# Last expert layer: tiles scattered to token order with the tokens' numbers, then loaded, added and stored in four pieces

**Profile.** One profiled execution on the slowest core, in us unless ns is written; L12 is line 12 of the kernel. 1 busy time (PEld: TensorE's weight loads), 2 busy tenths in 40 slices (PEclk: granted clock), 3 DMA queues, 4 the chain that ended last, 5 costly groups with the idle time before them and its releaser, 6 DMA issues.

```text
span 1139.5 us, 17315 instructions
## 1 busy us (share of the span) xinstructions
PE 897.6 (79%) x5433; PEld 683.2 (60%) x5434; DVE 561.0 (49%) x1684; ACT 463.9 (41%) x1024; POOL 350.5 (31%) x441
## 2 busy tenths in 40 slices
PE   5989998899895677787779973758994779968770
PEld 4546666754484466664458863548884567854660
DVE  2336657520012677765577770412333788665341
ACT  4755554376643243333146642423331344532220
POOL 5013223055024555232012310361225442105125
PEclk8999999899997799998889996788997698979895
DMA  7725452105745132230000003511111100000112
GB/s 231 231 82 177 142 176 77 38 35 207 261 131 142 33 102 82 72 99 1 0 1 1 1 6 92 192 52 54 57 55 42 27 15 10 1 1 35 56 49 74
DMA packets 90270, 89.40 MB, mean 78 GB/s; under 512 B 10167, under 2 KB 77499, under 8 KB 87739
## 3 DMA queue, kind: packets, MB, share of 16 engines
q1 hardware_dynamic: 76675, 45.94, 13.9%
q0 software_dynamic: 9104, 21.25, 6.0%
q10 hardware_dynamic: 4424, 21.34, 4.9%
HBM read 50.01 MB, written 37.22 MB: 77 GB/s over the span
## 4 chain that ended last, share of the span: by engine, by line
PE 57%; DVE 15%; POOL 7%; ACT 7%; issue 6%; DMA 5%; ACTq 2%; SPq 1%; DVEq 1%; POOLq 0%
PE psum L906 6%; PE psum L893 6%; PE psum L1051 5%; PE psum L1190 5%; PE psum L966 4%; PE psum L922 4%; POOL rows L770 4%; PE psum L1199 4%; PE psum L1038 3%; PE psum L943 2%; PE psum L1323 2%; ACTq L1714 2%; PE psum L1310 2%; PE psum L1026 2%; POOL got L790 2%
## 5 line engine op out<-in xcount | busy, mean ns | idle before, releaser
L701 POOL TENSOR_TENSOR PN<-RA,rs_w 128x616 f32<-128x616 f32 x64 | 80.1, 1254 | 206.0 <-DVE rs_w L1867 205.8
L1397 ACT ACTIVATE RH<-psum 128x384 f32<-128x384 f32 (+6 forms) x236 | 103.2, 477 | 91.6 <-PE psum L1038 42.1
L770 POOL DMA_INDIRECT rows<-XN,to_row x80 | 77.0, 963 | 127.8 <-DVE texp L2032 104.3
L922 PE MATMUL psum<-R,xnT 128*128 128x308 f32 x256 | 82.1, 460 | 8.2 <-DVE RA L1860 5.7
L1051 PE MATMUL psum<-RH,R 128*72 128x128 f32 x640 | 83.8, 281 | 0.0
L1866 DVE TENSOR_REDUCE rs<-RA 128x8 f32<-128x616 f32 x64 | 50.4, 787 | 65.3 <-ACT RA L1458 65.3
L893 PE MATMUL psum<-RH,CT 97*128 97x512 f32 (+1 forms) x160 | 77.1, 608 | 5.6 <-ACT RH L1397 2.4
L1397 ACT ACTIVATE R<-psum 128x385 f32<-128x385 f32 (+2 forms) x114 | 59.7, 529 | 49.0 <-issue 19.7
L1190 PE MATMUL psum<-mxT,RH 128*128 128x128 f32 x496 | 71.9, 290 | 7.3 <-DVE RH L2087 2.7
L1051 PEld LDWEIGHTS psum<-RH,R 128*72 128x72 f32 x640 | 76.5, 150 | 0.0
L728 POOL TENSOR_TENSOR R<-v_rows,rowmask 128x320 f32<-128x320 f32 x32 | 23.5, 738 | 167.2 <-PE psum L1051 150.1
(11 more groups left out here) (274 smaller groups left out, 1793.4 us busy)
## 6 DMA issues: line engine op xcount, KB each, us to landing
RP<-u SPq DMA_DIRECT2D x32, 576.0 KB, 4.2
u<-RV ACTq DMA_DIRECT2D x10, 1024.0 KB, 4.2
u<-RM ACTq DMA_DIRECT2D x8, 1024.0 KB, 4.0
RW<-in_L_ffn_w_dram SPq DMA_DIRECT2D x16, 256.0 KB, 3.0
R<-in_L_ffn_experts_w_dram SPq DMA_DIRECT2D x16, 256.0 KB, 3.2
outs<-row_out POOLq DMA_DIRECT2D x62, 64.0 KB, 2.0
rows<-zero_tile POOLq DMA_DIRECT2D x1, 2560.0 KB, 21.7
R<-in_L_ffn_Wl_ND2H_dram SPq DMA_DIRECT2D x1, 2048.0 KB, 9.1
```

The costliest lines, as they stand in the source:

```text
L701: g.tensor_tensor(by_key, z, spread(rs, 2, NK), ALU.mult).then_inc(pn_ready, 1)
L770: g.indirect_dma_start(R.rows[:, :], bass.IndirectOffsetOnAxis(ap=to_row[k][:, t:t + 1], axis=0), XN[:, t * D:(t + 1) * D], None).then_inc ...
L922: last = mm(bank[u][:, 0:QW], xnT[b % 2][:, :], T_all[:, b * KW + u * QW:b * KW + (u + 1) * QW], start=True, stop=True)
L1397: return a(o, i, ACT.Copy)
```

**Old kernel.**

| what | before |
|---|---|
| time, median of 3 runs | 1141.15 us (1140.03 to 1147.83) |
| the profiled execution, its own time | 1141.12 us |
| its span | 1139.5 us |
| mean granted clock of TensorE | 0.896 of full speed |
| busy: PE, DVE, ACT, POOL | 897.6, 561.0, 463.9, 350.5 us |
| last layer's scatter (L770, 16 indirect DMAs) | 1034.48 to 1055.7 us |
| its expert tiles, first transpose to last output copy | 1057.8 to 1108.7 us |
| gathers and adds (L790, L2049) | 1112.3 to 1134.0 us |

**Task.**

```python
def reference(x, ctx_768, ...):                     # x: (16, 128, 128), ctx: (16, 77, 96)
    x = x + _L0_xattn_ref(_layernorm(x), ctx_768, ...)
    x = x + _L0_ffn_ref(_layernorm(x), ...)           # experts, top 2 of 8, capped
    ...                                               # layers 1 and 2 in the same manner
    x = x + _L3_xattn_ref(_layernorm(x, axis=-1), ctx_768, mask_BxS2_bf1, ...)
    x = x + _L3_ffn_ref(_layernorm(x, axis=-1), L3_ffn_Wg_DN, L3_ffn_Wl1_ND2H, L3_ffn_Wl2_NHD)
    return x

# _L3_ffn_ref, the last layer: D = 128, H = 256, N = 8 experts, one of them shared
    s_raw_MN = x_MD @ Wg_DN
    routed = softmax(s_raw_MN[:, :7])
    idx_MK = top_k(routed, 1)                         # one routed expert for each token, gate 1
    for each expert n:
        a, bgate = split(x_MD @ w1_D2H[n], 2)
        y_MD += g_M[n][:, None] * ((silu(bgate) * a) @ w2_HD[n])
```

**Modification.** Rows of the last layer get one more column, the token's number (`ROW` = 129), which is scattered, loaded and copied along with the row. Rows that belong to no token carry numbers of spare rows, written at the program's start. Each finished tile of the last layer is scattered by GpSimd to the rows that its numbers name, in the new DRAM tensor `y`, in place of the store to `outs`. Then SyncE loads `y` in four pieces into `y_in`, VectorE adds a piece at a time to `X`, and SyncE stores a piece at a time. VectorE's expert loop is written out for four tiles in place of two, in both layers that use it, and GpSimd's loop over the last layer's tiles is unrolled. The two small tensors that were loaded into `row_in` at the start have buffers of their own. The normalised tokens of the last layer lie in `xn_ids`, with the number behind each row.

```diff
@@ -315,7 +315,12 @@
 
-        row_in = [sb(f"row_in{i}", [P, D]) for i in range(2)] + [RV[:, i * D:(i + 1) * D] for i in range(2)]
+        ROW = D + 1
+        small_in = [sb(f"small_in{i}", [P, D]) for i in range(2)]
+        row_in = [RV[:, i * ROW:(i + 1) * ROW] for i in range(4)]
+        row_id = [sb(f"row_id{i}", [P, 1], U32) for i in range(2)]
+        xn_ids = R1[:, 9 * 512:9 * 512 + NB * ROW].rearrange("p (t d) -> p t d", d=ROW)
+        y_in = R1[:, 0:NT]
         row_out = [sb(f"row_out{i}", [P, D]) for i in range(2)]
 
         xnT_all = RA[:, 0:NT]
...
@@ -329,11 +334,13 @@
         w2_3 = R1[:, 30 * 512:34 * 512]
 
-        rows_d = [nc.dram_tensor(f"rows{i}", [n + (2 * NT if i == 0 else 0), D], F32, kind="Internal")
+        rows_d = [nc.dram_tensor(f"rows{i}", [n + (2 * NT if i == 0 else 0), ROW if i == 2 else D], F32, kind="Internal")
                   for i, n in enumerate((CAP_ROWS, TILES2 * P, TILES3 * P))]
         outs_d = [nc.dram_tensor(f"outs{i}", [n, D], F32, kind="Internal")
                   for i, n in enumerate((CAP_ROWS, TILES2 * P, TILES3 * P))]
         u_d = [nc.dram_tensor(f"u{i}", [NB * KW, D], F32, kind="Internal") for i in range(2)]
+        y_d = nc.dram_tensor("y", [NT + TILES3 * P, D], F32, kind="Internal")
+        spare_ids = texp_i
         zero_tile = sb("zero_tile", [P, D])
         PN = sb("PN", [P, KW])
 
...
@@ -348,6 +355,8 @@
         for n in ("x ctx wqk0 wvo0 wqk1 wvo1 narrow2 narrow3 rowsof misc b2 mlp1 mlp3").split():
             arrives(n)
         zeroed, xn_kept = sem("zeroed"), sem("xn_kept")
+        ids_ready = sem("ids_ready")
+        y_in_sem = [sem(f"y_in{i}") for i in range(4)]
         filled, emptied = sem("stage_filled"), sem("stage_emptied")
         dve_step = sem("dve_step")
         weights_float = sem("weights_float")
...
@@ -435,6 +444,10 @@
         STORED_END = [RO2.stored0, RO3.stored0, RO3.stored0 + 16 * (TILES3 // 2)]
         COMBINE0 = [0, 2 * NB, 4 * NB]
 
+        def xn(n, t):
+
+            return xn_ids[:, t, 0:D] if n == 3 else XN[:, t * D:(t + 1) * D]
+
         def x_ready(layer, n):
 
             if layer % 2 == 0:
...
@@ -612,7 +625,9 @@
 
                     if r.at or not isinstance(it, int):
                         sp.wait_ge(mT_psum, r.at + 4 * it + s - 3)
-                    sp.dma_start(row_in[s][:, :], R.rows[ds((4 * it + s) * P, P), :]).then_inc(rows_loaded[s], 16)
+                    if R.n == 2 and (not isinstance(it, int) or it > 0):
+                        sp.wait_ge(m2_done, r.at + 4 * it + s - 3)
+                    sp.dma_start(row_in[s][:, 0:ROW if R.n == 2 else D], R.rows[ds((4 * it + s) * P, P), :]).then_inc(rows_loaded[s], 16)
                 for s in range(4):
                     one(0, s)
                 with sp.Fori(1, r.tiles // 4) as it:
...
@@ -629,10 +644,22 @@
                 load_rows(RO3)
 
-            with sp.Fori(0, NB) as b:
-                sp.wait_ge(*x_ready(last_layer - 1, b + 1))
-                sp.dma_start(out.rearrange("b s d -> s b d")[:, ds(b, 1), :].rearrange("s o d -> s (o d)"), X[:, ds(b * D, D)]).then_inc(written, 16)
-            sp.wait_ge(written, 16 * NB)
+            out_rows = out.rearrange("b s d -> s b d")
+            if last_layer < 8:
+                with sp.Fori(0, NB) as b:
+                    sp.wait_ge(*x_ready(last_layer - 1, b + 1))
+                    sp.dma_start(out_rows[:, ds(b, 1), :].rearrange("s o d -> s (o d)"), X[:, ds(b * D, D)]).then_inc(written, 16)
+                sp.wait_ge(written, 16 * NB)
+            else:
+                for s in range(2):
+                    sp.wait_ge(stored[s], STORED_END[2])
+                for q in range(4):
+                    sp.dma_start(y_in[:, q * 512:(q + 1) * 512].rearrange("p (t d) -> p t d", d=D),
+                                 y_d[q * 512:(q + 1) * 512, :].rearrange("(t p) d -> p t d", p=P)).then_inc(y_in_sem[q], 16)
+                for q in range(4):
+                    sp.wait_ge(combined, COMBINE0[2] + q + 1)
+                    sp.dma_start(out_rows[:, 4 * q:4 * q + 4, :], X[:, q * 512:(q + 1) * 512].rearrange("p (t d) -> p t d", d=D)).then_inc(written, 16)
+                sp.wait_ge(written, 16 * 4)
 
...
@@ -683,11 +710,16 @@
             g.tensor_copy(trash[:, :, :], picks).then_inc(const_done, 1)
             c.link(g.memset(zero_tile[:, :], 0.0))
 
+            g.iota(spare_ids[:, 0:TILES3], pattern=[[P, TILES3]], base=NT, channel_multiplier=1).then_inc(ids_ready, 1)
             pool.wait_ge(loaded["x"], 16)
             for i, n in enumerate((CAP_ROWS, TILES2 * P, TILES3 * P)):
-                view = rows_d[i][0:n, :].rearrange("(t p) d -> p t d", p=P)
+                view = rows_d[i][0:n, 0:D].rearrange("(t p) d -> p t d", p=P)
                 z = spread(zero_tile[:, :].rearrange("p (o d) -> p o d", o=1), 1, n // P)
                 pool.dma_start(view, z).then_inc(zeroed, 16)
+            pool.wait_ge(ids_ready, 1)
+            pool.dma_start(rows_d[2][:, D:ROW].rearrange("(t p) o -> p t o", p=P),
+                           spare_ids[:, 0:TILES3].bitcast(F32).rearrange("p (t o) -> p t o", o=1),
+                           allow_slow_non_contiguous=True).then_inc(zeroed, 16)
 
             def pool_attention(L, R=None):
 
...
@@ -763,12 +795,12 @@
 
             def scatter(R):
 
-                pool.wait_ge(zeroed, 16 * 3)
+                pool.wait_ge(zeroed, 16 * 4)
                 pool.wait_ge(routed, R.n + 1)
                 for t in range(NB):
                     for k in range(R.k):
                         g.indirect_dma_start(R.rows[:, :], bass.IndirectOffsetOnAxis(ap=to_row[k][:, t:t + 1], axis=0),
-                                             XN[:, t * D:(t + 1) * D], None).then_inc(scattered, 16)
+                                             xn_ids[:, t, :] if R.n == 2 else XN[:, t * D:(t + 1) * D], None).then_inc(scattered, 16)
                 pool.wait_ge(scattered, R.scatter0 + 16 * NB * R.k)
 
             def gather(R, pair, tile=None):
...
@@ -794,7 +826,15 @@
 
                 def one(it, s):
                     pool.wait_ge(m2_done, r.at + 2 * it + s + 1)
+                    if r.R.n == 2:
+                        g.indirect_dma_start(y_d[:, :], bass.IndirectOffsetOnAxis(ap=row_id[s][:, 0:1], axis=0),
+                                             row_out[s][:, :], None).then_inc(stored[s], 16)
+                        return
                     pool.dma_start(r.R.outs[ds((2 * it + s) * P, P), :], row_out[s][:, :]).then_inc(stored[s], 16)
+                if r.R.n == 2:
+                    for i in range(r.tiles):
+                        one(i // 2, i % 2)
+                    return
                 with pool.Fori(0, r.tiles // 2) as it:
                     one(it, 0)
                     one(it, 1)
...
@@ -827,10 +867,10 @@
             if last_layer >= 7:
                 narrow_body(ATT[3], RT[1])
             if last_layer >= 8:
+                g.iota(xn_ids.bitcast(I32)[:, :, D:ROW], pattern=[[P, NB], [0, 1]], base=0, channel_multiplier=1).then_inc(ids_ready, 1)
+                pool.wait_ge(ids_ready, 2)
                 scatter(RT[2])
                 store_rows(RO3)
-                for pair in range(NB // 2):
-                    gather(RT[2], pair)
 
...
@@ -1922,7 +1962,7 @@
                     c.link(tt(all_t[:, :], all_t[:, :], all_ve[:, :], ALU.mult))
                     c.link(stt(all_r[:, :], all_t[:, :], 1.5, all_r[:, :], ALU.add, ALU.mult))
                 for t in range(NB):
-                    ts(XN[:, t * D:(t + 1) * D], X[:, t * D:(t + 1) * D], all_mv[:, t, 0:1], all_r[:, t:t + 1],
+                    ts(xn(n, t), X[:, t * D:(t + 1) * D], all_mv[:, t, 0:1], all_r[:, t:t + 1],
                        ALU.subtract, ALU.mult).then_inc(xn_kept, 1)
 
             def route(R, at):
...
@@ -2042,11 +2082,10 @@
 
             def combine_last():
 
-                for t in range(NB):
-                    s = t % 4
-                    dve.wait_ge(gathered[s], 16 * ((2 * NB + t) // 4 + 1))
-                    xb = X[:, t * D:(t + 1) * D]
-                    tt(xb, got[s][:, :], xb, ALU.add).then_inc(combined, 1)
+                for q in range(4):
+                    dve.wait_ge(y_in_sem[q], 16)
+                    xb = X[:, q * 512:(q + 1) * 512]
+                    tt(xb, y_in[:, q * 512:(q + 1) * 512], xb, ALU.add).then_inc(combined, 1)
 
             def dve_shared(S, then=None):
                 def multiply(g):
...
@@ -2094,14 +2133,16 @@
                     tt(hidT[s][:, 0:nj, :], bank[s][:, 0:w].rearrange("p (j t) -> p j t", j=nj),
                        gate[s][:, 0:w].rearrange("p (j t) -> p j t", j=nj), ALU.mult).then_inc(hT_ready, 1)
 
-                def finish(it, s):
+                def finish(it, s, slot):
                     i = 2 * it + s
                     dve.wait_ge(m2_psum, r.at + i + 1)
                     if not isinstance(it, int) or it > 0:
```

(33 more changed lines are left out.)

**Outcome.** The edit saved 0.7% of the run time.

Over nine runs each the kernel went from 1144.86 us (1139.9 to 1151.08) to 1134.66 us (1131.5 to 1140.83). The ratio is 0.993, 95% interval 0.9905 to 0.9956. On 1144.86 us that is 8.0 us less (5.0 to 10.9), where 13.65 us less was forecast. The direction was right; the size was not.

The account below looks back on a forecast made before the run. The prediction saw the end bound by a serial path of sixteen gathers paced by GpSimd, not by bytes. It summed 1141.15 - 16 (tail) + 2 (expert loop) to about 1127.5 us, range 1121 to 1135.

Parts of the forecast that it names:

- a tail that gains 16 us: Serial path after the last expert tile: scatter, four loads and wide adds replace sixteen gathers and adds; about 16 us gained.
- a last loop that gives 2 us back: Last layer's 22 expert tiles: one more one-column VectorE copy each, 3.4 us in all, of which 2 us charged.
- this unrolling: Expert loop: unrolled further, with part of the new copy falling into waits, so 2 us charged of 3.4 us.
- the new copy: VectorE in the last layer's expert loop: one more copy of one column per tile, 0.154 us each.
- The four loads: Tail: SyncE loads 1 MB in four pieces, 4.2 us plus 0.5 us of issue, last piece there near 1116.5 us.
- the row that was used: Profile row behind the tail's load estimate: a 1 MB transfer of such rows landed in 4.2 us.
- 5.5 + 0.7 us: After the last add: 5.5 us of output store and program end before, plus 0.7 us estimated for a four times larger store.
- The scatter's round trip: Last layer's expert loop: 0.28 + 0.7 + 2.2 us, claimed to fit into two tile periods of 4.6 us.
- The late refill of the row buffers: Last layer's 22 tiles: with the longer store path, might stretch each by 0.8 us, giving about 1143 us; strongest opposing case.
- The 4-byte writes at the start: Program start: the many small writes were charged with nothing.

**Why the prediction was right in direction and wrong in size.**

The forecast was 13.65 us less, from a tail that gains 16 us and a last loop that gives 2 us back (that sum is 1127.15 us, put down as 1127.5 us). The kernel got 8.0 us faster (ratio 0.993, 0.9905 to 0.9956, so 5.0 to 10.9 us).

**The main cause.** The change also writes out VectorE's loop over the 40 expert tiles of the layer before, four tiles in place of two. The prediction named this unrolling only as something that softens the cost of the new copy in the last layer, and gave the layer before no term at all. That is the step that failed. With VectorE's expert loop written out alone (in both layers, as in the change), the kernel before became slower: 1152.45 us against 1142.14 us, ratio 1.0078 (1.0032 to 1.0123), 8.9 us more. Its trace has 4.9 and 3.0 us of loss right behind the 40 tiles and 0.5 us in the last layer's tiles. With the whole change but the loop over the 40 tiles rolled again, the kernel took 1128.48 us against 1141.71 us, ratio 0.9885 (0.9852 to 0.9918), 13.1 us less; all four of its times (at most 1131.21 us) lie below all nine of the change (at least 1131.5 us). That this comes close to the 13.65 us that the sum without such a term gave is in part luck: the tail gave some 3 us more than it was credited with, and about as much was lost elsewhere, as told below.

**How it loses.** The loop itself got faster: 111.8 us in place of 114.5 us for the 40 tiles in the profiled pair. Behind it the attention of the last layer took 139.6 us in place of 135.0 us with the same 864 matmuls, and the router's stretch (from the last normalisation to the router's scores) 14.8 us in place of 11.8 us with the same 48. That is a net loss of 4.8 us. Busy times of VectorE, ScalarE and GpSimd stayed within 0.4 us; the granted clock of TensorE fell from 0.85 to 0.81 and from 0.67 to 0.56. A router matmul took 361 ns at the median in place of 256 ns. In the record of the granted clock the low level, half of full speed, holds for 52.5 us of the attention and 13.2 us of the router's stretch, in place of 40.1 and 7.7 us. It shows over the other executions too: the mean granted clock was 0.886 to 0.897 in the nine of the change and 0.897 to 0.900 in the four with the loop over the 40 tiles rolled again.

When 3.3 us of useless copies were added behind the unrolled loop, these stretches went back to 135.3 and 11.8 us at 0.85 and 0.67 in the one execution that was profiled, with the unrolled code still there. So the code of the loop is not what makes them slow; how long after the start of the 40 tiles they come is the likely cause. This is argued and not shown outright. That execution was the fastest of ten, and over all ten the time was 2.7 us above the kernel before (0.8 us less to 6.2 us more) where unrolling alone cost 8.9 us (3.7 to 14.0), and these intervals overlap. That the clock is the carrier is read from the traces and the granted clocks; no run held the clock still.

The Trainium skill, page "TensorE: Matmul & The Clock Gate", section "Part 1: The HAM clock gate", says that the chip's schedule for setting the level runs free of the kernel, so that the same kernel meets the low level at different places. At the start of the kernel the traces agree: the same 32 matmuls, begun 13.1 to 13.6 us into the execution, took 2.67 us in three of seven traces and 4.3 to 4.9 us in four, whichever edits the kernel had. Behind the 40 tiles pure chance fits less well: the three traces with the shortened tiles and no delay each lost the same 3.0 us in the router's stretch, the four others none. With one trace for each kernel, what ties the level to the work there stays open.

**The tail: right, a little small.** Forecast 16 us, measured 18.8 us, from 31.1 us to 12.2 us between the start of the last output copy and the end; the new tail alone, put on the kernel before, brought 19.2 us (ratio 0.9832, 0.9783 to 0.9882). Two terms were off and cancelled in part. The four loads took from 1124.61 to 1130.56 us, 6.0 us, where 4.2 us and 0.5 us of issue were charged; the row that was used has one transfer of 1 MB and here four DMAs of 256 KB follow each other. The stretch from the last add to the end was forecast at 5.5 + 0.7 us, the 0.7 us without a row behind it, and took 2.7 us. Before, SyncE issued sixteen output stores, the last seven of them in 7.77 us of its queue, until 1134.49 us, half a microsecond past the last add; now there are four, issued until 1131.68 us. From the last issue to the end it was 5.0 us then and is 2.3 us now; no run shows why.

**The loop of the last layer: right.** It was charged with 2 us; from the first transpose to the start of the last output copy it went from 50.7 to 53.4 us, 2.7 us more. The new copy took 145 ns, near the 154 ns that were charged. The scatter's round trip was to fit into two tile periods, and it did: the wait for a free output buffer was 2.2 us in all. The late refill of the row buffers, named as the way to the other side, cost a few waits (5.1 us of TensorE's idle time ended by a row load, against 5.7 us before), not 0.8 us a tile; the whole stretch grew by 0.12 us a tile.

**The 4-byte writes at the start: open.** They were charged with nothing. The write of the spare numbers landed 30.8 us after its issue, behind the zeroing. In the profiled pair the 40 tiles began 5.6 us later after the change, which is more than the net 4.8 us of the unrolled loop, so from this pair alone it would be a rival for the main cause. Over seven traces it is not steady: the 40 tiles began at 763.9, 764.0 and 759.9 us in the three with row numbers and spare numbers, and at 755.2 to 760.4 us in the four without them. In the pair, 3.8 of the 5.6 us are there already at the first normalisation over all 16 tiles (93.4 and 97.2 us), behind the first matmuls, whose speed differed from trace to trace with any edit. Between the kernel before with the new tail alone (19.2 us less) and the whole change with the long loop rolled (13.1 us less) lie 6.1 us. Of these the traces show 2.9 us in the last layer's tiles (53.6 against 50.7); the rest wasn't isolated, and the two intervals overlap (0.9783 to 0.9882 and 0.9852 to 0.9918).

**What to carry to other kernels.**

Look for every place where a helper that the change edits is called; a loop shared by two layers changes both, and the term for the other one belongs in the sum. Where TensorE's granted clock moves between its two levels in the stretches behind an edit, a gain of 3 us may end as a net loss, as it did here with the unrolling alone (4.5 us in its trace, 8.9 us with an interval of 3.7 to 14.0 in the times), so such an edit is timed by itself before it rides along with another. One trace of a kernel is one draw: compare its time with the other executions before a reading rests on it. A serial row of small gathers on GpSimd with small adds behind it (16 of each here) is worth replacing: loading 1 MB in four pieces and adding 512 columns at a time took 18.8 us off the end of this kernel.

**What the runs showed of the hardware.**

- Useless work was not seen to add to the time: with the unrolled loop alone the kernel stood at a ratio of 1.0078 to its own before, with the same loop and 3.3 us of copies behind it at 1.0024. The two intervals overlap (1.0032 to 1.0123 and 0.9993 to 1.0054), so a gain by the copies is not shown; an added 3.3 us would have been 1.0107, above the second interval.
- The level that a stretch meets took one of two courses and not a spread of them. The same 48 matmuls of the router ran at a granted clock of 0.67 in 11.8 to 11.9 us in four traces, and at 0.55 to 0.57 in 14.8 us in three.
- The speed of the first matmuls differs from trace to trace, whatever the edit. One group of 32 matmuls took 2.67 us in the kernel before and 4.92 us in the changed kernel, but 2.67 us again in the changed kernel with the old tail and 4.28 us in the kernel before with the new tail. In the changed kernel the window view gives a granted clock of 1.00 for the first 40 us, because its record of the clock only begins at 33.9 us (at 11.8 us in the kernel before). There the durations are to be trusted, not the printed clock.
- The last scatter of 128 rows of 512 bytes by an indirect DMA landed in 2.2 us, a plain store of the same tile in 1.8 to 2.0 us; GpSimd is busy 0.96 us with the one and 0.54 us with the other.
- The times of one kernel spread as widely as the effects looked for here: 1139.73 to 1149.59 us in fourteen runs of the kernel before, and its mean granted clock (0.887 to 0.899) does not order them, with 1149.59 us at 0.897 and 1141.22 us at 0.895. What makes that spread is not known.
